# Where GpSimd stops for the landings of its row gathers and scatters, in a graph network kernel

### What does this kernel compute?

```python
h = relu(layernorm(x))
# layer 1: every edge has a 32 x 32 matrix, made of its 16 attributes
edge_mats = (edge_attr @ W_bond + b_bond).reshape(-1, 32, 32)
for _ in range(4):
    msg = einsum('eij,ej->ei', edge_mats, h[dst])
    agg = segment_sum(msg, src, num_segments=12500)
    h = gru_cell(agg, h, W_ih, W_hh, b_ih, b_hh)
x = x + h
# layer 2: deg = edges per dst, norm = rsqrt(deg[src]) * weight * rsqrt(deg[dst])
x = x + segment_sum(relu(layernorm(x))[src] * norm[:, None], dst, num_segments=12500)
```

### What does the change do?

The sort stops at tiles 7, 13 and 19 of an iteration in place of 8 and 16. In the steps the stop before the second tile of a group is taken out; its condition is joined to the stop inside the second tile, and the stops inside the tiles move from 8 to 11 in the first tile and to 6 in the second. The gathers of node sums wait before each group of 7 for those of the group before. The weights products of the group before are issued in two blocks, 8 ahead of the first tile's waits for `a_masked` and `h_by_quarter` and 9 ahead of the second's, in place of one after each pair of outer products.

```diff
                         for u in range(J1):
-                            if u in (8, 16):
+                            if u in (7, 13, 19):
                                 pool.wait_ge(s_sc[b], i * (16 * J1) + 16 * u)
                                 hold(pool)
...
+            STOPS = (11, 6)
...
                                     if u == 0 and past:
                                         pool.wait_ge(s_t, n0 * NB + (j * NB + NB))
                                         hold(pool)
-                                    if u == 0 and (j or past):
+                                    if (u == 0 and not j and past) or (u == STOPS[1] and j):
                                         other = b * GI if j else (1 - b) * GI + GI - 1
                                         pool.wait_ge(s_hg[other], (s * USES[b if j else 1 - b] + i) * (16 * J3) + (16 * J3 if j or b else 0))
                                         hold(pool)
-                                    if u == HALF:
+                                    if u == STOPS[j]:
                                         pool.wait_ge(s_hg[r], (s * USES[b] + i) * (16 * J3) + 16 * u)
                                         hold(pool)
...
                         for g in range(NG):
+                            if g:
+                                pool.wait_ge(s_g[g - 1], s * (16 * GB) + 16 * GB)
+                                hold(pool)
                             for h in range(g * GB, (g + 1) * GB):
                                 pool.indirect_dma_start(
...
                             for j in range(GI):
+                                if past:
+                                    weigh(ng - 1, 1 - b, n0 * NB + RING, K1 * j // GI, K1 * (j + 1) // GI)
                                 pe.wait_ge(s_a, n0 + (j + RB + 1))
                                 pe.wait_ge(s_hb, n0 + (j + RB + 1))
                                 for g in range(NB):
...
                                     last.then_inc(s_t, 1)
-                                    if past:
-                                        k = j * NB + g
-                                        weigh(ng - 1, 1 - b, n0 * NB + RING, k, k + 1 if k < GI * NB - 1 else K1)
```

### Where does the old version spend its time?

The page is one execution under the profiler, slowest core; times in us unless marked ns, Lnnn a source line. Parts: engine busy times, 40 slices in busy tenths (PEclk is TensorE's granted clock), DMA queues, the critical chain, the costliest instruction groups (busy, mean ns, idle before and its releaser), DMA issues. The chain is left out here.

```text
span 30593.2 us, 273443 instructions
## 1 busy us (share of the span) xinstructions
PE 17906.1 (59%) x73252; PEld 11411.0 (37%) x73253; DVE 12302.5 (40%) x18995; ACT 6385.1 (21%) x11838; POOL 18890.2 (62%) x19883
## 2 busy tenths in 40 slices
PE   6555554777777677777766777766777775000004
PEld 5333332444444444444444444444444443000004
DVE  8777776333333333333333333333333333111113
ACT  5333332222222122222212222222222221000000
POOL 2666666666666566666656666656666665777772
PEclk6776776888888788888878888888888887555555
DMA  3333332111111111111111111111111111222224
GB/s 102 103 105 102 104 104 77 28 28 29 29 28 29 26 28 29 29 28 29 29 25 29 29 28 29 28 27 28 28 29 29 28 29 31 62 61 61 61 61 129
DMA packets 2423091, 1449.77 MB, mean 47 GB/s; under 512 B 1772221, under 2 KB 2253002, under 8 KB 2404167
## 3 DMA queue, kind: packets, MB, share of 16 engines
q1 hardware_dynamic: 720484, 980.18, 11.0%
q0 software_dynamic: 635936, 335.84, 6.9%
q10 hardware_dynamic: 1066560, 132.51, 2.8%
HBM read 1035.83 MB, written 411.12 MB: 47 GB/s over the span
## 5 line engine op out<-in xcount | busy, mean ns | idle before, releaser
L1121 POOL DMA_INDIRECT h_rows<-h_table,rec x12928 | 12195.1, 943 | 7629.0 <-DMA h_rows<-h_table,rec 3902.5
L1307 PE MATMUL outer<-a_masked,h_by_quarter 128*128 128x272 f32 x25856 | 8259.3, 448 | 5909.0 <-DVE h_by_quarter L1167 5909.0
L1307 PEld LDWEIGHTS outer<-a_masked,h_by_quarter 128*128 128x128 f32 x25856 | 5509.9, 219 | 10008.5 <-issue 8878.5
L1275 PE MATMUL msg_psum<-outer_sums,w_bond_blocks 128*128 128x512 f32 x13736 | 7638.6, 646 | 0.0
L1353 ACT COPY outer_sums<-outer 128x544 f32<-128x544 f32 x6464 | 3957.8, 612 | 15701.7 <-PE outer L1307 15701.7
L868 POOL DMA_INDIRECT edges_by_node<-row,place x3125 | 2992.0, 957 | 1702.5 <-issue 882.4
L1159 DVE TENSOR_TENSOR a_masked<-rec,gates 128x4352 f32<-128x4352 f32 x808 | 3782.0, 4681 | 21.5 <-DMA rec<-edges_by_node 21.5
L1607 POOL DMA_INDIRECT messages_by_bucket<-ms,ix x3232 | 3110.5, 962 | 1009.3 <-issue 942.5
L1167 DVE TENSOR_TENSOR h_by_quarter<-h_rows,gates 128x2048 f32<-128x2048 f32 x808 | 1848.5, 2288 | 4383.6 <-DMA h_rows<-h_table,rec 4383.6
L1275 PEld LDWEIGHTS msg_psum<-outer_sums,w_bond_blocks 128*128 128x128 f32 x13736 | 2902.2, 211 | 886.9 <-issue 221.9
L1176 DVE TENSOR_TENSOR_SCAN scan<-carry_flags,scan,msg_psum 128x512 f32<-128x512 f32 x404 | 517.0, 1280 | 5633.9 <-PE msg_psum L1275 5633.9
(11 more groups left out here) (273 smaller groups left out, 13062.9 us busy)
## 6 DMA issues: line engine op xcount, KB each, us to landing
h_rows<-h_table,rec POOLq DMA_INDIRECT x12928, 2.4
key_row<-source_keys SPq DMA_DIRECT2D x125, 1600.0 KB
rec<-edges_by_node SPq DMA_DIRECT2D x1010, 168.0 KB, 4.9
carry_flags<-carry_flags SPq DMA_DIRECT2D x505, 256.0 KB
chunk_sums<-scan_t ACTq DMA_DIRECT2D x1616, 64.0 KB
low_key_row<-source_low_keys SPq DMA_DIRECT2D x126, 800.0 KB, 5.7
mr<-messages_by_bucket SPq DMA_DIRECT2D x220, 392.0 KB, 3.0
messages_by_bucket<-zeros SPq DMA_DIRECT2D x125, 689.5 KB
```

What stands on the lines that cost most here:

```text
L1121: pool.indirect_dma_start(out=hb[r][:, u, :], out_offset=None, in_=ht, in_offset=bass.IndirectOffsetOnAxis(ap=rec[r][:, u, W_DST:W_DST + 1 ...
L1275: last = pe.matmul(pm[:, 0:GW], wb[:, k, :], ts[b][:, k, :], start=(k == 0), stop=(k == K1 - 1))
L1307: last = pe.matmul(pt[g % RING][:, u, 0:KC], hq[j][:, g * GPB + u, :, :].rearrange("p q d -> p (q d)"), am[j][:, g * GPB + u, :, :].rearra ...
```

### What were the times without the change?

| | us |
|---|---|
| median of three executions | 30571.79 (30557.53 to 30605.35) |
| the profiled execution, its own time | 30594.79 |
| its span in the profile | 30593.2 |
| busy: GpSimd (POOL) | 18890.2 (62%) |
| busy: TensorE products (PE) | 17906.1 (59%) |
| busy: VectorE (DVE) | 12302.5 (40%) |
| busy: ScalarE (ACT) | 6385.1 (21%) |
| granted TensorE clock, mean share of full | 0.759 |

### What was expected?

The prediction took GpSimd to set the pace, so that the number of its stops counts. Its terms, -850 - 20 + 320 + 100 = -450 us, gave 30,120 us, range 29,900 to 30,330.

### Faster or slower?

The edit saved 2.4% of the run time.

The changed kernel takes 29840.07 us against 30590.82 us before: 0.9755 of the time, 95% interval 0.9744 to 0.9765. Its profiled execution has a span of 29836.6 us, 756.6 us less than the 30593.2 of before.

The account below looks back on a forecast made before the run.

Parts of the forecast that it names:

- GpSimd's issuing sets the pace in the sort and in the steps: Sort and steps: GpSimd's scatters, gathers and the gaps before them fill nearly all the time, so the number of stops counts directly.
- The sort: +320 us for a third stop: Sort: a third stop in each of 125 iterations costs +210 to +460 us, taken as +320.
- The node sums and the ends of the steps: +100 and -20 us: Node sums: 52 new stops on the path cost +100 us; shorter step ends save some 20 us, an estimate.
- The steps: -850 us for one stop fewer in each of 404 groups: Steps: a stop costs 2.43 us, an ordinary gap 0.33; one stop fewer per group saves 404 x 2.10 = 850 us.
- 1040 us for the case that its delay goes along: Steps: if the delay of the long stop before the second tile goes with it, the saving nears 1040 us.
- The products ahead of h, off the path but for some 20 us: Steps: weights products move into TensorE's 8 us idle stretches and only shorten each step's end, some 20 us in all.
- the earlier loads at the stop at 11, at some 200 us: Steps: if the earlier scan moves the loads of records onto the stop at 11, the saving of 850 us sinks towards 650.
- The way to end slower, products on a cold TensorE that hold up the buffers: Steps: products at idle clock delay outer products and gathers' buffers; steps save only 250 us, giving 30,820 us; chance of slower 0.05.

### Why was the prediction wrong in size?

The forecast was 30,120 us in a range of 29,900 to 30,330; the kernel takes 29840.07 us. The direction was right, and the gain was 751 us where 450 had been forecast. In what follows a stop is a wait of GpSimd until gathers or scatters that it issued have landed; the 32 gathers of a group are counted from 0, and the second tile begins with gather 16.

- **That GpSimd's issuing sets the pace in the sort and in the steps** was right. Its busy times in both did not change (12195.1 and 12196.1 us in the steps), and the sum of the changed gaps, -754 us, is the change of the span, -756.6.
- **The sort: +320 us for a third stop** was right: +329 us. The three stops of an iteration take 1.97, 4.42 and 3.11 us on average, where the two took 1.97 and 4.59. Why some of them are long no run shows.
- **The node sums and the ends of the steps: +100 and -20 us** was right: 52 new stops turned the gaps between these gathers from 121.6 into 219.8 us, +98, and the waits for the last stores of a step fell by 32 us in all (by 34 with the products moved alone).
- **The steps: -850 us for one stop fewer in each of 404 groups** is the term that was mis-sized; it measured -1149 us. The step that failed was to price the stop that goes at the mean of all stops, 2.43 us less an ordinary gap of 0.33. That mean mixes quiet stops of 2.2 us with a long one of 3.11 us, and it was the long one that went. The prediction had named this one as among the long, with 3.48 us in one group, and had set 1040 us for the case that its delay goes along, without the working of that figure (3.48 us would give 404 x 3.15 = 1270), but took the mean. By place among the gathers, the removed stop gave 404 x 2.80 = 1131 us, and a gap of now and then 1.48 us behind it another 94; the stop that moved from 8 to 11 took 93 back, and the other stops gave 16.
- **The main cause** is therefore that the change took out one landing wait in four and, with it, the meeting of that wait with other transfers. Of the 1131 us of the removed stop some 365 are that meeting (3.11 us less the 2.2 of a quiet stop, in 404 groups); the rest is a quiet stop less an ordinary gap. A landing that falls together with SyncE's loads of flags and records took longer here: the stop took 5.40 us where the flags were issued before the gather that it waits for, and 2.42 where they came over 0.5 us after its start. With only these loads held back until after the stop, the kernel got 307 us faster and the stop fell from 3.11 to 2.30 us. With only the stops of the steps changed it took 29426.58 us, 1142 us less than before and some 400 less than with the whole change, whose new stops in the sort and the node sums only cost time.
- The DMA share in a stretch of 10 us around such a meeting, from the run in which only the weights products were moved, shows the crowding. Each digit is the busy share of 16 DMA engines in a fortieth of the stretch, in tenths; the loads are issued from 2 us on, the gather that the stop ahead of gather 8 waits for at 3.3 us, and the stop ends at 9.2 us.

```profile
DMA  2000110001200237493298538997522100594959
GB/s 37 0 0 0 29 37 0 0 0 29 37 0 0 33 82 90 98 147 96 101 150 135 87 122 302 365 272 137 106 59 82 65 27 0 81 144 72 152 79 145
```

The gathers alone are the 1 and 2 every few digits at the left; the loads bring 7, 9 and 8. The 4 to 9 at the right end follow ScalarE's stores, issued at 7.7 us. The Trainium skill, page "DMA: Bandwidth & Descriptors", section "Issuing engines are not separate DMA queues", says that transfers started by the scalar, sync and gpsimd engines run on the same 16 DMA engines and interleave. This case agrees: the wait for a landing that took 2.19 us took 4.83 us in that run.

- **The products ahead of h, off the path but for some 20 us**, came out right in sum, but by luck. With the new stops they change next to nothing in the steps' gaps (6480.2 us with them, 6473.5 without), because two effects cancel. With the products in the loop GpSimd waits at times at a group's first stop for TensorE's outer products, and moving the products ahead of h takes these 85 us away; the stop at 11 takes 90 us more with them. Moved alone, they made the kernel 687 us slower: VectorE's scan no longer waits for them, the loads behind the scan come 14 us earlier in the group (7.5 us after its first gather in place of 21.4, on average), and they meet the stop at 8. In the change that stop moved to 11 at the same time, some 5 us behind the loads, and takes 2.42 us. The prediction had feared the earlier loads at the stop at 11, at some 200 us; that stop cost 93 more than the one at 8 before, but its length follows ScalarE's stores (2.50 us with them near the gather that it waits for, 2.23 without) and not the loads.
- **The way to end slower, products on a cold TensorE that hold up the buffers**, did not happen. The products alone did slow the kernel, but the time lay in the stop at 8, 1057 us more, and none of the idle time ahead of the gathers in that run is put down to TensorE.
- The price of a stop is not its own length alone. With the quiet stop ahead of gather 8 (2.19 us) taken out and all others kept, the kernel got 1092 us faster, not the 760 of its own gap, because the stop ahead of gather 16 then missed the loads.

### What carries over to other kernels?

When one of several waits in a loop goes, read the mean wait at each place in the loop and not the mean over all: here 2.43 us over all hid three of 2.2 and one of 3.11. A wait for a landing is priced together with the other queues' transfers near it, so ask what starts those transfers and where they move when any engine gets faster. The parts of a change should be tried apart: here the steps' new stops alone gave 1142 us where the whole change gave 751, because the new stops of the sort and of the node sums took back 329 and 66. The move of the weights products was a loss of 687 us alone and made no difference beside the new stops.

### What did the runs show beyond that?

Ahead of the second gather of a group the gap is 1.48 us in place of 0.30 in 76 of 404 groups, every fifth one of a step, before and after; before, the same held ahead of gather 17 in 80 groups, also every fifth. One such place:

```profile
5597.86 0.94 POOL L1121 DMA_INDIRECT h_rows<-h_table,rec  x1 [1.48 <-issue]
5599.11 0.94 POOL L1121 DMA_INDIRECT h_rows<-h_table,rec  x1 [0.30 <-issue]
```

Without a stop ahead of gather 16 the gap of 1.48 us ahead of gather 17 was gone, in the changed kernel and with the stops alone; its cause stays open. And 16 gathers without a stop between them (the quiet stop taken out) were issued at the ordinary gap of 0.30 us, but for that second one, so nothing in these runs shows that more gathers under way slow their issuing.
